# Self attentions of the first decoder block: from split bf16 through device memory to fp32 on the chip

**Profiler page.** One profiled execution on the slowest core, in us unless ns is written; L12 is line 12 of the kernel. 1 busy time (PEld: TensorE's weight loads), 2 busy tenths in 40 slices (PEclk: granted clock), 3 DMA queues, 4 the chain that ended last, 5 costly groups with the idle time before them and its releaser, 6 DMA issues. The chain is left out here.

```text
span 2129.5 us, 41568 instructions
## 1 busy us (share of the span) xinstructions
PE 1559.2 (73%) x15933; PEld 913.5 (43%) x15933; DVE 1151.1 (54%) x2306; ACT 888.5 (42%) x1518; POOL 635.2 (30%) x520
## 2 busy tenths in 40 slices
PE   3683584499999722969899588548888888989726
PEld 1452354133333422944456255313444444444525
DVE  2573584588887135549542457335555555555144
ACT  1351362177777421311354235223545455555304
POOL 2011113000000052727444000112455445545215
PEclk8896796599999855979999779756999999999857
DMA  8523312322120070210000000031121212211202
GB/s 219 135 74 84 90 55 67 80 42 38 36 39 15 1 264 0 79 32 0 1 1 2 0 2 2 21 109 33 43 54 32 53 32 51 52 32 25 79 11 58
DMA packets 118170, 108.87 MB, mean 51 GB/s; under 512 B 21888, under 2 KB 100904, under 8 KB 117224
## 3 DMA queue, kind: packets, MB, share of 16 engines
q1 hardware_dynamic: 115560, 101.43, 18.2%
q0 software_dynamic: 2432, 4.99, 0.9%
HBM read 58.64 MB, written 27.99 MB: 41 GB/s over the span
## 5 line engine op out<-in xcount | busy, mean ns | idle before, releaser
L1806 DVE TENSOR_REDUCE ta_mxp<-ps 128x1 f32<-128x401 f32 x512 | 264.3, 569 | 264.7 <-PE ps L1721 261.9
L2225 DVE TENSOR_REDUCE ac_mxp<-ps 128x2 f32<-128x802 f32 x256 | 239.7, 986 | 63.0 <-PE ps L2148 61.2
L2251 ACT ACTIVATE w<-ps 128x512 f32<-128x512 f32 (+1 forms) x416 | 215.1, 604 | 89.6 <-PE ps L2164 76.7
L1829 ACT ACTIVATE ta_prob<-ps 128x2048 f32<-128x2048 f32 (+1 forms) x112 | 196.5, 1755 | 120.6 <-PE ps L1761 120.6
L2148 PE MATMUL ps<-kflat,ac_qb 48*128 48x401 bf16 x512 | 111.6, 360 | 52.4 <-DMA kflat<-kd 27.5
L1757 PE MATMUL ps<-qxf,ta_k 32*128 32x256 f32 (+1 forms) x1664 | 133.6, 405 | 12.8 <-ACT ta_shiftT L1847 9.2
L1721 PE MATMUL ps<-ta_kb,ta_qb 96*128 96x401 bf16 x512 | 130.4, 355 | 13.4 <-DMA ta_kb<-ta_kh 12.7
L1893 POOL TENSOR_TENSOR yT<-ta_prob 128x1024 f32<-128x1024 f32 x40 | 94.0, 2351 | 138.5 <-ACT ta_prob L1829 117.4
L2164 PE MATMUL ps<-ac_qb,kflat 50*128 50x256 bf16 x768 | 123.7, 280 | 12.2 <-ACT w L2251 4.9
L1893 POOL TENSOR_TENSOR z<-ta_prob 128x1024 f32<-128x1024 f32 x40 | 94.1, 2353 | 107.1 <-ACT ta_prob L1829 87.4
L2184 PE MATMUL ps<-w,vflat 128*32 128x256 f32 (+1 forms) x1664 | 121.0, 408 | 0.5 <-ACT w L2251 0.5
(11 more groups left out here) (367 smaller groups left out, 3479.3 us busy)
## 6 DMA issues: line engine op xcount, KB each, us to landing
ta_kb<-ta_kh SPq DMA_DIRECT2D x128, 100.1 KB
ta_kb<-ta_kl SPq DMA_DIRECT2D x64, 100.1 KB
kflat<-kd SPq DMA_DIRECT2D x32, 150.1 KB
v<-p_vt SPq DMA_DIRECT2D x16, 256.0 KB, 3.2
a_vs<-v SPq DMA_DIRECT2D x32, 128.0 KB, 2.7
e_wi<-in_e_in SPq DMA_DIRECT2D x1, 4096.0 KB, 13.4
e_wd<-in_e_down SPq DMA_DIRECT2D x2, 2048.0 KB, 16.0
kd<-c_part SPq DMA_DIRECT2D x36, 100.0 KB, 2.3
```

What stands on the lines that cost most here:

```text
L1806: v.tensor_reduce(mxp[:, qt * G + g, c:c + 1], k.ps[:, turns.bank(slot), 0:401], AX.X, ALU.max).then_inc(scores_read.s, 1)
L1829: a.activation(prob[0:rows, n % 3, :, 0:w], k.ps[0:rows, 2:6, 0:w], ACT.Exp, scale=scale).then_inc(exp_done.s, 1)
L2225: v.tensor_reduce(mxp[:, :, j // 4, j % 4], k.ps[:, 2 * (m % 2):2 * (m % 2) + 2, 0:401], AX.X, ALU.max).then_inc(scores_read.s, 1)
L2251: a.activation(prob[0:rows, slot(s, u), :], k.ps[0:rows, 4 + n % 3, :], ACT.Exp, scale=scale).then_inc(exp_done.s, 1)
```

**Starting point.**

| what | before |
|---|---|
| median of 3 runs | 2134.96 us (2133.04 to 2138.66) |
| time of the profiled execution | 2131.44 us |
| its span | 2129.5 us |
| mean granted TensorE clock | 0.854 |
| PE, DVE, ACT, POOL busy | 1559.2, 1151.1, 888.5, 635.2 us |
| DMA packets, bytes | 118170, 108.87 MB |

**Computes.**

```python
def _L0_attn_ref(x, Wq, Wk, Wv, Wo):
    ...                                      # H = 16, hd = C // H = 8, heads of 2 * hd = 16
    scores = (jnp.einsum('bhnd,bhmd->bhnm', q_r, k_r) + jnp.einsum('bhnd,bhmd->bhnm', q_i, k_i)) / jnp.sqrt(jnp.float32(hd))
    causal = jnp.tril(jnp.ones((N, N), dtype=bool))
    scores = jnp.where(causal[None, None], scores, -jnp.inf)
    probs = jax.nn.softmax(scores, axis=-1)
    out_r = jnp.einsum('bhnm,bhmd->bhnd', probs, v_r)
    out_i = jnp.einsum('bhnm,bhmd->bhnd', probs, v_i)
    ...
    return out @ Wo

def _L0_xattn_ref(x, cross_input, Wk, bk, Wq, bq, Wv, bv, Wck, ...):
    ...                                      # D = 8
    q = _heads(x @ Wq + bq)
    k = _heads(x @ Wk + bk)
    v = _heads(x @ Wv + bv)
    att = jnp.einsum('bhqd,bhkd->bhqk', q, k) * scale
    att = jnp.where(causal[None, None], att, -jnp.inf)
    y = jnp.einsum('bhqk,bhkd->bhqd', jax.nn.softmax(att, axis=-1), v)
    ...                                      # + the cross attention, then
    return y @ Wp + bp

x = _layernorm(x + _L0_attn_ref(x, ...))
x = _layernorm(x + _L0_xattn_ref(x, ctx_512, ...))
```

**Patch.** q and k weights are spread so that each head has 32 rows (16 or 8 of them used), the biases likewise by a small matmul. `stage_project_heads` writes q, k and the values in fp32 to on-chip memory. `stage_turned` works in 32 steps of two heads: mask and scores once, row maxima, exponents with their row sums from ScalarE, the rows divided on GpSimd, transposed block by block on TensorE (six blocks for two heads), copied out of PSUM by VectorE (3 of 4) and ScalarE (1 of 4), and used as the moving side of the multiplication by the values. The projection of the cross queries, which still goes to device memory, becomes a block of its own. The blocks that only fill or copy constants are cut from the diff.

```diff
--- before.py
+++ after.py
@@ -306,73 +306,6 @@
-class Scratch:
...
@@ -386,22 +319,6 @@
-class Values:
...
@@ -533,440 +450,6 @@
-def stage_attention(nc, k, name, T, scale, mask, qs, ks, vals, out):
...
@@ -1288,6 +771,337 @@
+def blocks_of(mask):
+
+    if mask is None:
...
+    if mask == "causal":
+        return dict(cols=384, q=((1, 0, 2), (0, 256, 1)), turned=((0, 0, 0), (1, 0, 128), (1, 1, 256)),
+                    weigh=((0, 0, 256, 0), (1, 256, 128, 128)))
...
+def spread_heads(dst, D):
+
+    return dst.rearrange("p (h r) -> p h r", r=32)[:, :, 0:D]
+def stage_spread_biases(nc, k, wide, unit, bias, D):
...
+def stage_spread_weights(nc, k, by_vec, by_act):
...
+def stage_project_heads(nc, k, units, vw, vrow, vv):
+
+
+    mm, act, vec, filled = (k.sems[n] for n in ("mm", "act", "vec", "filled"))
+    HD = vw.shape[1]
+    jobs = []
+    for n in range(max(len(units), NT)):
+        jobs += [("rows", n)] if n < len(units) else []
+        jobs += [("values", n)] if n < NT else []
+    with nc.Block() as block:
+        @block.gpsimd
+        def _(g):
+            g.memset(vv[:, :, HD:HD + 32], 0.0).then_inc(filled.s, 1)
+            g.wait_ge(filled.s, filled.at(1))
+
+        @block.tensor
+        def _(pe):
+            for u, (kind, n) in enumerate(jobs):
+                if u >= 8:
+                    done = vec if u % 2 else act
+                    pe.wait_ge(done.s, done.at((u - 8) // 2 + 1))
+                if kind == "rows":
+                    w, c, dst, bias = units[n]
+                    ins = pe.matmul(k.ps[:, u % 8, :], w, k.xT[:, c * 512:(c + 1) * 512], start=True, stop=True)
+                else:
+                    ins = pe.matmul(k.ps[:, u % 8, 0:HD], k.xT[:, n * P:(n + 1) * P], vw, start=True, stop=True)
+                ins.then_inc(mm.s, 1)
...
+def stage_turned(nc, k, name, rows, D, scale, mask, q, kk, val, out, home=None):
...
+    G = P // rows
+    PG = G // 2
+    NS = B * H // G
+    NP = NS * PG
+    RP, RT = 4, 6
+    lay = blocks_of(mask)
+    W = lay["cols"]
+    at_q = {qt: (c, n * P) for qt, c, n in lay["q"]}
+    TW = len(lay["turned"]) * P
+    by_act = [u for u in range(2 * NP) if (u % 4 == 0 if mask == "causal" else u % 2 == 0 and mask is None)]
+    by_vec = [u for u in range(2 * NP) if u not in by_act]
+    (scores, maxed, negmax, exped, inverted, scaled, turned, moved_a, moved_v, weighed, stored) = (k.sems[n] for n in (
+        "scores", "scores_read", "negmax", "exp_done", "inverted", "divided", "st_ready", "act", "vec", "probs_used",
+        "out_read"))
+
+    def head(u):
+
+        i, h = divmod(u, 2)
+        s, p = divmod(i, PG)
+        b, j = divmod(s, B * H // G // B)
+        g = 2 * p + h
+        return b, j, g, rows * g
+
+    def mover(u):
+
+        if u in by_act:
+            return moved_a.s, moved_a.at(by_act.index(u) + 1)
+        return moved_v.s, moved_v.at(by_vec.index(u) + 1)
+
...
+            @block.tensor
+            def _(pe):
+                def plain_scores(i):
+                    if i > 1:
+                        pe.wait_ge(exped.s, exped.at(i - 1))
+                    if mask == "causal":
+                        for h in range(2):
+                            pe.matmul(k.ps[:, 2 * (i % 2) + h, P:3 * P], k.identb[:, :],
+                                      k.mask_qk[:, :].unsqueeze(1).broadcast_to([P, 2, P]), start=True, stop=False,
+                                      skip_group_check=True)
+                    for qt, c, n in lay["q"]:
+                        for h in range(2):
+                            b, j, g, r = head(2 * i + h)
+                            qs = q[r:r + D, j, b * N + qt * P:b * N + (qt + 1) * P]
+                            bank = k.ps[:, 2 * (i % 2) + h, :]
+                            ins = pe.matmul(bank[:, c:c + n * P], qs, kk[r:r + D, j, b * N:b * N + n * P],
+                                            start=(mask != "causal"), stop=True, skip_group_check=True)
+                    ins.then_inc(scores.s, 1)
+                def turn(i):
+                    pe.wait_ge(scaled.s, scaled.at(i + 1))
+                    for h in range(2):
+                        u = 2 * i + h
+                        if u > 2:
+                            pe.wait_ge(*mover(u - 3))
+                        for qt, t, c in lay["turned"]:
+                            c0 = at_q[qt][0] + t * P
+                            ins = pe.transpose(k.ps[:, 4 + u % 3, c:c + P], prob[:, i % RP, h, c0:c0 + P], k.ident[:, :])
+                        ins.then_inc(turned.s, 1)
+                def weigh(i):
+                    s, p = divmod(i, PG)
+                    if p == 0:
+                        pe.wait_ge(stored.s, stored.at(s))
+                    for h in range(2):
+                        pe.wait_ge(*mover(2 * i + h))
+                    for n, (t, c, w, o) in enumerate(lay["weigh"]):
+                        for h in range(2):
+                            b, j, g, r = head(2 * i + h)
+                            ins = pe.matmul(k.ps[r:r + rows, 7, o:o + w], val(b, t, j, g),
+                                            pt[:, (2 * i + h) % RT, c:c + w], start=(n == 0), stop=(n == 1),
+                                            skip_group_check=True)
+                    ins.then_inc(weighed.s, 1)
+                for i in range(NP + 4):
+                    if i < NP:
+                        plain_scores(i)
+                    if 0 <= i - 3 < NP:
+                        turn(i - 3)
+                    if 0 <= i - 4 < NP:
+                        weigh(i - 4)
+            @block.vector
+            def _(v):
+                def maxima(i):
+                    v.wait_ge(scores.s, scores.at(i + 1))
+                    banks = k.ps[:, 2 * (i % 2):2 * (i % 2) + 2, :]
+                    if mask == "causal":
+                        for qt, c, n in lay["q"]:
+                            ins = v.tensor_reduce(mx[:, i % 2, :, qt:qt + 1], banks[:, :, c:c + n * P], AX.X, ALU.max)
+                    else:
+                        ins = v.tensor_reduce(mx[:, i % 2, :, :], banks.rearrange("p h (q n) -> p h q n", q=2), AX.X,
+                                              ALU.max)
+                    ins.then_inc(maxed.s, 1)
+                    v.wait_ge(maxed.s, maxed.at(i + 1))
+                    v.tensor_scalar(negm[:, i % 2, :, :], mx[:, i % 2, :, :], -scale, None, ALU.mult).then_inc(negmax.s, 1)
+                def move(u):
+                    if u >= RT:
+                        v.wait_ge(weighed.s, weighed.at((u - RT) // 2 + 1))
+                    v.wait_ge(turned.s, turned.at(u + 1))
+                    bank = k.ps[:, 4 + u % 3, 0:TW]
+                    if mask == "after":
+                        v.tensor_tensor(pt[:, u % RT, :], bank, kept[:, :], ALU.mult).then_inc(moved_v.s, 1)
+                    else:
+                        v.tensor_copy(pt[:, u % RT, :], bank).then_inc(moved_v.s, 1)
+                def invert(i):
+                    v.wait_ge(exped.s, exped.at(i + 1))
+                    if i > 1:
+                        v.wait_ge(scaled.s, scaled.at(i - 1))
+                    v.reciprocal(inv[:, i % 2, :, :], sums[:, i % 2, :, :]).then_inc(inverted.s, 1)
+                def store(s):
+                    v.wait_ge(weighed.s, weighed.at((s + 1) * PG))
+                    v.tensor_copy(out[:, s * N:(s + 1) * N], k.ps[:, 7, 0:N]).then_inc(stored.s, 1)
+                for i in range(NP + 5):
+                    if i < NP:
+                        maxima(i)
+                    for u in (2 * i - 6, 2 * i - 5):
+                        if u in by_vec:
+                            move(u)
+                    if 0 <= i - 1 < NP:
+                        invert(i - 1)
+                    if 0 <= i - 5 < NP and (i - 5) % PG == PG - 1 and mask != "after":
+                        store((i - 5) // PG)
+            @block.scalar
+            def _(a):
+                def exponent(i):
+                    a.wait_ge(negmax.s, negmax.at(i + 1))
+                    if i > 1:
+                        a.wait_ge(inverted.s, inverted.at(i - 1))
+                    if i >= RP:
+                        a.wait_ge(turned.s, turned.at(2 * (i - RP) + 2))
+                    for h in range(2):
+                        for qt, c, n in lay["q"]:
+                            ins = a.activation(prob[:, i % RP, h, c:c + n * P], k.ps[:, 2 * (i % 2) + h, c:c + n * P], ACT.Exp,
+                                               bias=negm[:, i % 2, h, qt:qt + 1], scale=scale,
+                                               accum_out=sums[:, i % 2, h, qt:qt + 1])
+                    ins.then_inc(exped.s, 1)
+                def move(u):
+                    if u >= RT:
+                        a.wait_ge(weighed.s, weighed.at((u - RT) // 2 + 1))
+                    a.wait_ge(turned.s, turned.at(u + 1))
+                    a.activation(pt[:, u % RT, :], k.ps[:, 4 + u % 3, 0:TW], ACT.Copy).then_inc(moved_a.s, 1)
```

(195 more changed lines are left out.)

379 lines of the change are left out of this document (removed).

**Predicted.** The prediction took TensorE to bound the attention steps at 2.85 us, with VectorE close behind. Preparations saving 28 and 14 us and attentions losing 34 summed to -8 us: 2127 us, range 2102 to 2158.

**Outcome.** New time over old: 1.0566, so slower.

The changed kernel takes 2256.44 us (median of 4 runs, 2251.62 to 2262.84) against 2136.18 us before (median of 4 runs on the same chip, 2133.04 to 2138.66): ratio 1.0566, 95% interval 1.0535 to 1.0597. It is slower by 120 us. Its profiled execution has a span of 2249.8 us and a mean granted clock of 0.821 (before: 0.854).

What follows compares the result with a forecast made beforehand.

Steps and rivals of the forecast that it cites:

- the two preparations: Stretches before the first exponent of each self attention: 53.9 to 26 us and 60.5 to 46 us, saving 28 and 14.
- 2.75 us of TensorE work in a step: Two-head attention step: causal scores 0.8, weighing 0.7, six transposes 0.7, mask and gaps 0.5 us.
- 2.85 us a step: Each of 32 two-head steps in an attention, estimated from 2.75 us on TensorE and 2.4 on VectorE.
- VectorE following closely: VectorE's work in a step: maxima 0.65 and 0.4, copies and small operations 1.3, 2.4 us against TensorE's 2.75.
- 99 us an attention: Each self attention: 91 us of steps plus 8 of filling and draining, against 82.3, giving back 17 us twice.
- The way to the slower side: Attention steps at 3.4 us, TensorE waiting in order for exponents and GpSimd's row scaling: adds 35 us, 2162; slower overall 0.31.
- The forecast total of 2127 us: Whole kernel, likeliest case: -28 - 14 + 34 = -8 us; range 2102 to 2158 us; chance of faster 0.47.
- 42 us saved and 34 lost: Saved: 28 and 14 us in the stretches before the attentions; lost: 17 us in each of two attentions.

**Why the prediction was wrong.**

The main cause of the measured outcome: in the changed kernel TensorE waits 1.85 us in every second step for VectorE's copy out of the only output bank, which stands last in VectorE's round (its work for one step), and with these waits its granted clock falls from 0.98 and 1.00 in the two attentions before to 0.64 and 0.60. Each attention takes 162 or 166 us instead of 82. With that copy moved to the front of VectorE's round, and nothing else, the kernel took 2131.58 us instead of 2256.44.

The parts of the loss can be told apart, as far as one execution of each kernel shows. The two attentions took 328.4 us together in the changed kernel, 246.1 us where the wait was kept but filled with unused matmuls, and 206.5 us where a second output bank removed it; the kernel's times, 2256.44, 2173.98 and 2135.86 us, fall alike. So about 82 us of the 122 come from the low clock, and about 40 are the wait itself at full clock. The same shows within one run, the changed kernel with its scores contracted over all 32 rows of a head: two steps took 7.4 us at a granted clock of 1.00 and 10.25 us at 0.67.

Step by step:

- Forecast 26 and 46 us for the two preparations, after 53.9 and 60.5. Measured 30.0 and 47.4. This held, with 5 us too few in sum; the 24 stores of the cross queries still took 15.4 us.
- Forecast 2.75 us of TensorE work in a step. The price was right at 2.4 GHz: in the kernel with two output banks a step's mask, scores, transposes and weighing took 0.39, 0.92, 0.88 and 0.84 us, partly overlapping, and a step in which TensorE waited for nothing took 2.76 us. At 1.2 GHz the same work filled 5.0 us, and the prediction had no term for that level.
- Forecast 2.85 us a step, with VectorE following closely, and 99 us an attention. This is the step that failed. It added up the work of each engine and took the largest sum, and did not follow which wait stands last: the diff has one bank for the output, a wait for its copy ahead of every second weighing, and that copy last in VectorE's order. Without the wait an attention took 102.3 and 104.1 us, close to the 99; with it 162 and 166. Even without the wait the step was set by an engine that the sum did not price: GpSimd's four multiplications, 2.98 us.
- The way to the slower side was named as TensorE waiting for the exponents and for GpSimd, at 3.4 us a step and 2162 us. It was the wrong wait: over both attentions TensorE waited 0.9 us for GpSimd ahead of the transposes, 1.9 us for the exponents ahead of the mask, and 48.1 us for the output copy ahead of the weighing, and the step was 5.1 us.
- The forecast total of 2127 us, 8 us faster, lies near what the change is worth without the flaw: 5.8 us faster (2131.58 against 2137.36) with the copy moved. That nearness is partly luck. The forecast had 42 us saved and 34 lost. The changed kernel saved 37 us in the preparations and 7 us between the first attention and the second preparation, and with the copy moved the attentions took 108.3 and 104.6 us instead of 82.3, 48 us more, in an execution of 2139.4 us.

These lines of the kernel after show where TensorE's idle time of both attentions was, ahead of the weighing, the scores and the transposes (busy us, mean ns | idle before, releaser):

```profile
L1000 PE MATMUL ps<-a_pt,v 128*32 128x128 f32 (+1 forms) x512 | 88.0, 498 | 48.1 <-DVE o L1046 48.1
L976 PE MATMUL ps<-k,q 16*128 16x256 f32 (+3 forms) x512 | 91.2, 496 | 0.0
L988 PE MATMUL ps<-ident,a_prob 128*128 128x128 f32 x384 | 82.8, 375 | 0.9 <-POOL a_prob L1100 0.9
```

48 us of idle time look too small to explain attentions that are 164 us longer. Part of the rest is in the mean lengths: the weighing's records average 498 ns here and 341 with two output banks, the transposes' 375 and 294.

That the wait pulled the clock down is shown: with the transposes kept and the wait gone, the granted clock was 0.93 and 0.92 over the attentions, and 1.00 over 30 us in their midst; with the wait kept and filled with unused matmuls it was 0.95, and 1.00 over 95 us. What part the transposes have in it is not shown. With the transposes made as ordinary matmuls and the output copy still last, the granted clock was 0.93 in both attentions and the kernel took 2208.34 us, but the added work also took each wait from 1.85 us to 1.12, so the kind of instruction and the idle time changed together. That idle time is not everything shows in the kernel with the copy moved: at the start of its first attention TensorE was busy for all of 25.00 us, transposes included, at a granted clock of 0.50, before the clock rose. The Trainium skill, TensorE: Matmul & The Clock Gate, Part 4: PE-mode transpose, says that the full clock does not engage for transposes. The run with ordinary matmuls is what one would expect by that; the kernel with two output banks limits it: six transposes in a step of 2.96 us did not bring the clock down. The same page, A second HAM failure mode, tells of a kernel whose short idle times between groups of matmuls, from cycling through PSUM, make the clock swing between its two levels; this case's trace agrees, with idle times of 1.85 us and the same scores at 0.92 us in one step and 1.65 us in the next. How much the 16 or 8 rows of the scores add was not settled either: contracting over 32 gave 26 us and a clock of 0.71 with the wait in place. In that run the clock stayed at 1.00 over 11.6 us that held both the transposes and a full wait of 1.85 us, so a single such wait did not always bring it down.

**What to carry to other kernels.**

When a change puts a ring of steps on several engines, the sum of each engine's work is only a floor: for every buffer with one slot, find the copy that frees it and count what stands ahead of that copy on its own engine. A copy that another engine waits for goes first in its engine's round, even where that engine itself could make it later at no cost; here that order alone was worth 125 us.

Where a step's work is mostly TensorE's, price it at both clock levels before forecasting. An idle time can cost far more than its length: here one of 1.85 us in about every 10 us, worth some 40 us of waiting, carried about 82 us of slow clock with it.

**What the runs showed of the hardware.**

- GpSimd's multiplication of a row block by a per-row value in on-chip memory took 925 ns for 256 columns and 605 ns for 128 in the changed kernel, 2.98 us for the four of a step. With the wait gone this, and not TensorE or VectorE, sets the step of 2.96 us: over 30 us GpSimd was busy for 30.00, TensorE for 28.67 and VectorE for 23.61.
- An exponent with a row sum is two records on ScalarE: besides the exponent a read of the accumulator of about 0.20 us, 52.1 us in all over 256 of them.
- The granted clock can differ in the same code: with the scores over 32 rows the same instructions ran for 11.6 us at 1.00, in the 10.25 us of an earlier pair of steps at a mean of 0.67 and in the 20 us after it at 0.75, with no difference in the program.
